# A 64-step attention recurrence: three engines' written-out loops become hardware loops

## The diff under test

The Python loops over the recurrence's steps on VectorE, GpSimd and ScalarE become hardware loops (`Fori`): on VectorE and ScalarE 32 passes with two steps in the body, on GpSimd 63 passes with one. The instructions in a step stay the same and keep their order. The step number `l` is now an expression of the loop's register, and so is every threshold made from it, such as `base + l * PER + k[0] - back`; on GpSimd the addresses `pre[:, l + 1, ...]`, `ahist[:, l, ...]` and `shist[:, l + 1, ...]` are too.

```diff
@@ -509,7 +509,7 @@
             link(encoder_location(0))
             base = ch[0]
             PER = 7
-            for l2 in range(L // 2):
+            with v.Fori(0, L // 2) as l2:
                 for l in (2 * l2, 2 * l2 + 1):
                     k = [0]
 
@@ -870,7 +870,7 @@
                 g.wait_ge(s["s_rdy"], l + 2)
                 g.tensor_copy(shist[:, l + 1, :], s2[:, :]).then_inc(s["shist_rdy"], 1)
 
-            for l in range(L - 1):
+            with g.Fori(0, L - 1) as l:
                 g.wait_ge(s["pb_free"], l + 1)
                 g.tensor_copy(prebuf[:, :, :], pre[:, l + 1, :, :]).then_inc(s["prebuf_rdy"], 1)
                 keep(l)
@@ -967,7 +967,7 @@
             c.copy(toep[:, :], tr_f[:, :]).then_inc(s["toep_hi"], 1)
             c.wait_ge(s["w_in"], 16 * NW)
             c.activation(gates_g[:, :], gates_g[:, :], ACT.Tanh)
-            for l2 in range(L // 2):
+            with c.Fori(0, L // 2) as l2:
                 for l in (2 * l2, 2 * l2 + 1):
                     for n, (u0, u1) in enumerate(CHUNKS):
                         c.wait_ge(s["pact_rdy"], len(CHUNKS) * l + n + 1)
```

## What the kernel has to compute

```python
def step(carry, tgt):
    s, c, alpha = carry
    f = lax.conv_general_dilated(alpha, conv_w, (1,), 'SAME', dimension_numbers=('NCH', 'OIH', 'NCH'))
    e = jnp.einsum('a,bta->bt', va, jnp.tanh(enc_proj + (s @ Wa_s.T)[:, None, :] + jnp.einsum('bft,af->bta', f, Wa_f) + ba))
    e = jnp.where(mask, e, jnp.float32(-1e+30))
    alpha_new = jax.nn.softmax(e, axis=1)[:, None, :]
    g = jnp.einsum('bt,btd->bd', alpha_new[:, 0], hbatch)
    y = jnp.tanh(g @ L_gy_w.T + L_gy_b + s @ L_sy.T) @ L_yy_w.T + L_yy_b
    rec = tgt @ L_ys.T + s @ L_ss.T + g @ L_gs_w.T + L_gs_b
    ig, fg, cg, og = jnp.split(rec, 4, axis=1)
    c_next = _sig(fg) * c + _sig(ig) * jnp.tanh(cg)
    s_next = _sig(og) * jnp.tanh(c_next)
    return ((s_next, c_next, alpha_new), y)
```

## Baseline

| | |
|---|---|
| median of 3 runs | 1397.88 us |
| the profiled execution | 1397.88 us |
| its span, first to last instruction | 1396.1 us |
| instructions in the span | 36254 |
| mean granted TensorE clock | 0.759 of full speed |
| PE busy | 1111.1 us (80%) |
| DVE busy | 639.7 us (46%) |
| ACT busy | 374.4 us (27%) |
| POOL busy | 203.4 us (15%) |

### One profiled run, no edit

How to read it: one execution, slowest core, us unless ns; L and a number is a source line. 1 busy time by engine, 2 the same in 40 slices (tenths; PEclk the granted TensorE clock), 3 DMA queues, 4 the chain that set the end, 5 groups by cost and what they waited for, 6 DMA issues and landing times.

```text
span 1396.1 us, 36254 instructions
## 1 busy us (share of the span) xinstructions
PE 1111.1 (80%) x14151; PEld 734.1 (53%) x14152; DVE 639.7 (46%) x2224; ACT 374.4 (27%) x1198; POOL 203.4 (15%) x375
## 2 busy tenths in 40 slices
PE   3887777877877877875699999998167757898897
PEld 1576776777777777532344444443033333365653
DVE  4655555555555555447122222224658875422235
ACT  2322222222222222110122222221068740033320
POOL 0000000000000000000111111114632300022222
PEclk7855555555555555588799999999579988999999
DMA  7100000000000000111544455564500031167643
GB/s 193 24 1 0 0 0 0 0 0 0 0 0 0 0 0 0 45 61 46 203 136 135 135 177 184 155 236 123 141 1 0 0 128 67 61 208 246 200 136 113
DMA packets 38725, 110.27 MB, mean 79 GB/s; under 512 B 6485, under 2 KB 6869, under 8 KB 35990
## 3 DMA queue, kind: packets, MB, share of 16 engines
q1 hardware_dynamic: 17366, 56.29, 12.2%
q0 software_dynamic: 10080, 33.04, 8.2%
q10 hardware_dynamic: 11232, 20.45, 4.0%
HBM read 82.99 MB, written 26.77 MB: 79 GB/s over the span
## 4 chain that ended last, share of the span: by engine, by line
PE 48%; DVE 19%; issue 16%; ACT 7%; DMA 6%; POOL 1%; SPq 1%; POOLq 0%; DVEq 0%; ACTq 0%
PE bank L1294 13%; PE bank L1157 9%; PE bank L1309 6%; PE bank L1178 4%; DMA region<-in_w 2%; PE bank L1228 2%; PE bank L1168 2%; DVE encloc L505 2%; PE bank L1281 2%; PE bank L1134 2%; PE bank L1245 2%; ACT prob L976 2%; ACT tg L979 2%; DVE xres L785 1%; DMA work<-hid_d,tli 1%
## 5 line engine op out<-in xcount | busy, mean ns | idle before, releaser
L1294 PE MATMUL bank<-region,work 128*128 x624 | 236.1, 523 | 0.0
L1294 PEld LDWEIGHTS bank<-region,work 128*128 128x128 f32 x624 | 116.0, 196 | 76.7 <-issue 69.2
L1157 PE MATMUL bank<-va,th 128*16 128x2 f32 x4096 | 126.2, 167 | 20.9 <-ACT th L974 20.9
L747 DVE SCALAR_TENSOR_TENSOR ga<-gth,bank 128x256 f32<-128x256 f32 (+1 forms) x78 | 28.7, 368 | 242.8 <-ACT gth L1017 242.8
L1157 PEld LDWEIGHTS bank<-va,th 128*16 128x16 f32 x4096 | 119.0, 103 | 39.5 <-ACT th L974 37.8
L893 POOL DMA_INDIRECT work<-hid_d,tli x78 | 74.0, 949 | 437.8 <-PE bank L1281 265.2
L1134 PE MATMUL bank<-al,region 128*128 128x16 f16 x2080 | 115.9, 175 | 19.8 <-DVE al L552 18.9
L1309 PE MATMUL bank<-region,zT 128*128 x250 | 120.4, 594 | 1.2 <-DVE zT L754 1.2
L1134 PEld LDWEIGHTS bank<-al,region 128*128 128x128 f16 x2080 | 105.5, 104 | 29.0 <-DVE al L552 27.3
L1136 PE MATMUL bank<-al,region 128*128 128x16 f16 x2080 | 106.7, 174 | 0.0
L1136 PEld LDWEIGHTS bank<-al,region 128*128 128x128 f16 x2080 | 102.2, 104 | 0.0
(11 more groups left out here) (244 smaller groups left out, 1619.0 us busy)
## 6 DMA issues: line engine op xcount, KB each, us to landing
y_d<-work ACTq DMA_DIRECT2D x78, 256.0 KB, 2.2
region<-in_w SPq DMA_DIRECT2D x16, 1024.0 KB, 5.3
region<-in_w SPq DMA_DIRECT2D x32, 512.0 KB, 5.4
hid_d<-hid SPq DMA_DIRECT2D x16, 256.0 KB, 4.5
region<-in_w SPq DMA_DIRECT2D x16, 256.0 KB, 4.6
region<-in_s SPq DMA_DIRECT2D x3, 1024.0 KB, 4.7
xres<-in_x SPq DMA_DIRECT2D x8, 256.0 KB, 4.0
region<-comb_d SPq DMA_DIRECT2D x2, 1024.0 KB, 10.7
```

The costliest lines, as they stand in the source:

```text
L1157: ins = t.matmul(EB[0:B, 2 * u:2 * u + 2], th[:, u * B:(u + 1) * B], va2[:, :], start=False, stop=(u == NU - 1))
L1294: ins = t.matmul(bank[2 + b.par][x * TG:(x + 1) * TG, 0:2 * I], xgT[b.par][:, c, x * TG:(x + 1) * TG], up[:, bass.ds(at[x], 1), c, :].rear ...
```

## Expected

The prediction took the dependent VectorE, ScalarE and TensorE chain of the 64-step recurrence as the bound. Of a 0.52 us upper sum it took 0.45 us a step, 29 us in all: 1397.9 to 1427 us, range 1407 to 1455 us.

## Measured

Change in run time: +0.53%.

The changed kernel takes 1404.77 us (median of 11 runs, 1401.34 to 1409.57) against 1397.88 us (11 runs, 1394.36 to 1400.15): ratio 1.0053, 95% interval 1.004 to 1.0066.

What follows compares the result with a forecast made beforehand.

Steps and rivals of the forecast that it cites:

- A lone wait with its threshold ready ahead: In the recurrence, a single wait whose threshold is ready before its semaphore costs nothing; ScalarE stays free, GpSimd has microseconds of slack.
- The branch: VectorE's turn from L572 to L505, every two steps: 0.47 against 0.21 us adds 0.26 us, 0.13 us a step.
- Second waits: On VectorE before L526, L552 and L569, a second wait behind the last one: up to 0.39 us a step.
- 0.52 us upper sum: Most a recurrence step could lose on VectorE, second waits plus branch; 0.45 us was taken, as some hides under running instructions.
- the 0.13 us: Extra at a VectorE wait: L807 starts 0.16 us after its producer, written-out L572 0.03 us after L570.
- The strongest way to no slowdown: Recurrence: thresholds computed during first waits, branch behind TensorE's wait; under 0.05 us a step, 1400 us; within 0.5%: chance 0.07.

## Afterwards

### Why the forecast had the sign right and the size four times too large

**The main cause.** The change makes the kernel 6.9 us slower (1397.88 to 1404.77 us, ratio 1.0053, 1.004 to 1.0066) because VectorE, on the critical chain of the 64-step recurrence, now branches back every second step at a place where it has no idle time: the last instruction of a step to the first of the next goes from 0.21 to 0.40 us. With the same loop turned so that the branch falls into the wait for the scores, the recurrence took 512.9 us in place of 517.4 us and the kernel 1399.48 us, not distinguishable from the kernel before (1399.36 us beside it); with one step a pass, twice the branches, it took 521.6 us and the kernel 1412.63 us. With VectorE's steps written out and the other two loops kept, the kernel took 1397.62 us: the loss is VectorE's alone.

**A lone wait with its threshold ready ahead costs nothing, so ScalarE and GpSimd are free: right for the two engines.** The run with only their two loops shows it: the recurrence took 509.7 us with them, 509.3 us without. That is the sum over all their waits; single waits were not tested.

**The branch, forecast at up to 0.26 us every two steps: right in kind, near in size.** I took it from the attention stage's loop (0.47 us across the branch, from L807 to L797) against the written-out turn of the recurrence (0.21 us, from L572 to L505). These are two different pairs of instructions. The attention stage's own pair takes 0.28 us inside the body, and 0.47 - 0.28 = 0.19 us is what the branch adds there. Measured in the recurrence are 0.40 us against 0.21 us, the same 0.19 us, in 31 turns: about 6 of the recurrence's 8.1 us. The trace before has the same instructions at the attention loop's line as the trace after has at the new loop's, for one the branch:

```profile
L823 DVEq COMPARE_BRANCH  x7: 50/56/63, 1045.4 to 1120.8; - x7
```

**Second waits, forecast at up to 0.13 us in three places of each step: this is the step that failed.** It made up 0.39 us of the 0.52 us upper sum (25 us over 64 steps). Measured are 0.04 us in front of L526, in the steps inside the body only, and nothing in the other two places. All that the branch doesn't explain comes to about 2 of the 8.1 us.

In front of L552 and L569 no threshold was worked out behind the late wait. For L552 the trace after has the wait for GpSimd's history (L551) 0.7 us before L552 itself (60.1 against 60.8 us), so it is passed first, and no register operation at its line:

```profile
L551 DVEq EVENT_SEMAPHORE  x64: 21/21/21, 60.1 to 577.5; - x64
L552 DVE CAST al<-bank x64: 190/191/192, 60.8 to 578.2; 128x32 f16<-128x32 f32 x64
```

From L548 to L552 it is 0.77 us before and 0.76 us after. In front of L569 the sequencer's wait is one instruction, again without a register operation at its line, before and after the change in this order:

```profile
L568 DVEq EVENT_SEMAPHORE  x64: 444/445/448, 64.5 to 573.8; - x64
```

```profile
L568 DVEq EVENT_SEMAPHORE  x64: 356/357/361, 63.5 to 580.9; - x64
```

The sequencer stands in this wait 0.09 us less, as it gets there later, and it still has 0.357 us to wait for ScalarE. So the register work of the instructions ahead went into the waiting; from L565 to L569 it is 0.41 us in both kernels (307.09 to 307.50 before, 309.96 to 310.37 after).

Only in front of L526 is there no such room. In the steps inside the body TensorE's product of the state ends at 311.14 us (the row below, 310.89 + 0.25), when L505 has been running since 310.87 us. Written out, L526 starts 0.36 us after L505, so it was due at 311.23 us, 0.09 us after the product; it starts at 311.27 us:

```profile
310.89 0.25 PE L1151 MATMUL bank<-sst,ws 128*128 128x16 f16 x3 [0.60 <-DVE sst L572]
```

Here the trace before has a wait of 21 ns for VectorE's own counter, at 57.4 us and so well ahead of the first L526 at 57.8 us. The trace after has a register operation of 46 ns in its place, at 56.6 us and so just ahead of the first L526 at 56.7 us:

```profile
L521 DVEq EVENT_SEMAPHORE  x64: 21/21/21, 57.4 to 566.7; - x64
```

```profile
L521 DVEq FUSED_REGOPS  x64: 46/46/60, 56.6 to 574.0; - x64
```

With the counter's wait put ahead of the wait for TensorE, and nothing else changed, the distance from L572 to L526 fell from 0.61 to 0.58 us.

**Where the 0.13 us came from.** I had read them in the kernel before, in the attention stage's loop, as the price of a wait with a threshold in registers: L807 starts 0.16 us after its producer. But L807 also has a destination address made from the loop's register. The trace before keeps the two apart: the threshold of the wait between L804 and L807 is a register operation at L805, and it is done before L804 starts; the register operation at L807's own line runs only after L804 has ended:

```profile
1084.64 0.05 DVEq L805
1084.69 0.09 issue
1084.78 0.96 DVE arec L804
1085.74 0.03 issue
1085.77 0.07 DVEq L807
1085.84 0.05 issue
1085.89 0.07 DVE region L807
```

The operation at L807 stands there 28 times, for the 28 steps inside the loop, and not for the four outside it, of which one is shown here:

```profile
L807 DVEq FUSED_REGOPS  x28: 57/57/82, 1035.5 to 1120.6; - x28
...
1122.29 0.95 DVE L804 RECIPROCAL arec<-bank 128x128 f32<-128x128 f32 x1
1123.28 0.43 DVE L807 SCALAR_TENSOR_TENSOR region<-bank,gates_g,arec 128x128 f32<-128x128 f32 x1
```

Outside the loop L807 starts 1123.28 - (1122.29 + 0.95) = 0.04 us after L804. So the 0.12 us difference is the price of an address worked out after the wait, while the threshold, worked out ahead of it, cost nothing even there. VectorE's instructions in the recurrence have fixed addresses, so the price didn't carry over to them. The trace before had this to show ahead of any run.

**The strongest way to no slowdown** was that thresholds hide in waits and the branch behind the last instruction and the wait for TensorE. Its first half came close: two of the three places cost nothing, though there no threshold stood behind the late wait at all, and the third cost 0.04 us. Its second half failed, since the branch delays L505, whose result L526 reads, by 0.19 us. Nothing could hide this behind TensorE: written out, L526 already starts 0.09 us after TensorE's product has ended (308.36 against 308.02 + 0.25 us).

**Fewer instructions to fetch gained nothing.** The instruction queue q14 moved 17 packets in place of 34, but the written-out recurrence ran at 8.08 us a step (L569 at 307.50, 315.58 and 323.67 us), with no idle time in front of L505 to win back. The Trainium skill ("Runtime: NRT & Kernel Launch", Instruction fetch mechanics) calls the cost of fetching the next block of a long straight program "mostly hidden"; the trace before agrees, by the same rows. It also says that a taken branch to a block no longer held stalls until that is fetched; the turn here costs 0.19 us and is wholly hidden when placed in idle time, and no run here shows a longer stall (7.2 us of idle time in 31 turns, 0.23 us each).

**Not settled:** of the 0.06 us that a step inside the body costs, 0.04 us stand in front of the first addition and 0.01 us between the first two (their joint row takes 0.40 us in place of 0.39 us). Of these, 0.03 us are shown by the swapped waits to be the threshold behind the late wait; the rest was not tested.

### What to carry to other kernels

A hardware loop costs what its branch and its register work add at the place where they stand. On an engine of the dependent chain, turn the loop so that the branch falls where that engine waits long for another (here 1.34 us before the maximum): that made the loop's cost in the recurrence go from 8.1 to 3.6 us, with the same instructions. Before a price is taken from another loop, look which sequencer instructions stand at that line, and compare the same pair of instructions inside the body and across the branch: that difference (0.19 us in the attention stage) was the same in the new loop, while the gap at L807 (0.16 us) held the price of an address behind a wait, and not that of a threshold.

### What the runs showed of the hardware

Register work was free where the sequencer would have waited anyway: VectorE's wait for ScalarE shrank from 445 to 357 ns and the work behind it started no later. The compare-and-branch on VectorE is 56 ns as an instruction, but 0.14 us pass before the next instruction shows, and with the counter (40 ns) and the next pass's register operations (63 ns) a turn adds 0.19 us to a chain that runs through it.
